# Outer Hadamard transform of W2: sixteen fp32 products in the first stage in place of GpSimd's butterflies beside the routed tiles

### What does this kernel compute?

```
x = x + fp8_product(layernorm(x), ctx)          # per batch, values rounded to fp8, amax over the whole tensor
x = x + shared_experts(ln(x)) + routed_top2(ln(x))   # 2 shared and 16 routed experts
x = x + attention(ln(x), ctx)                   # 16 heads
hidden = silu(x @ W1.T) * (x @ W3.T)            # width 2048
x = x + fwht(hidden) @ W2.T                     # Walsh-Hadamard transform along 2048
```

### What was edited?

The outer transform becomes 16 fp32 products of a 128 x 128 block matrix (eight copies of the Hadamard matrix of order 16 on the diagonal) with 128 x 512 tiles of W2, whose rows the host has reordered. They stand in the first phase: SyncE loads the tiles after the inputs of that phase through a ring of four, TensorE multiplies, ScalarE copies the results out of PSUM (eight before it waits for the scales, eight after the first two scalings), and SyncE stores them. GpSimd's butterflies, loads and stores go. The raw head weights are now allocated after the first phase's buffers are released. The last phase reads the scratch tensor by the same rows as before.

```diff
-W2_COLS = 64
-W2_CHUNKS = D // W2_COLS
-W2_EARLY = 2
+W2_TILES, W2_RING = FH // P, 4
...
+        outer = al.sb("outer", [P])
+        w2_raw = al.sb("w2_raw", [W2_RING, D])
+        w2_mixed = al.sb("w2_mixed", [W2_RING, D])
...
+            sp.dma_start(outer[:, :], consts[2]).then_inc(outer_in, 16)
+
+            def w2_load(i):
+                if i >= W2_RING:
+                    sp.wait_ge(w2_done, i - W2_RING + 1)
+                sp.dma_start(w2_raw[:, i % W2_RING, :], W2[i * P:(i + 1) * P, :]).then_inc(w2_in[i % W2_RING], 16)
+
+            for i in range(W2_RING):
+                w2_load(i)
+            for i in range(W2_TILES):
+                if i + W2_RING < W2_TILES:
+                    w2_load(i + W2_RING)
+                sp.wait_ge(w2_ready, i + 1)
+                sp.dma_start(W2_scratch[i * P:(i + 1) * P, :], w2_mixed[:, i % W2_RING, :]).then_inc(
+                    w2_stored[i % W2_RING], 16)
+            for i in range(W2_RING):
+                sp.wait_ge(w2_stored[i], 16 * (W2_TILES // W2_RING))
...
             act.activation(ident_bf[:, :], ident[:, :], ACT.Copy).then_inc(const_ready, 1)
+            def w2_out(tiles):
+                for i in tiles:
+                    act.wait_ge(w2_done, i + 1)
+                    if i >= W2_RING:
+                        act.wait_ge(w2_stored[i % W2_RING], 16 * (i // W2_RING))
+                    act.activation(w2_mixed[:, i % W2_RING, :], banks[i % TB][:, :], ACT.Copy).then_inc(w2_ready, 1)
+
+            w2_out(range(W2_TILES // 2))
             act.wait_ge(scale_ready, 1)
...
             scale_group(0, xn[:, 0:TB, :], 0)
             scale_group(1, raw[:, 0:TB, :], 1)
+            w2_out(range(W2_TILES // 2, W2_TILES))
             for b in range(B):
                 if b + 1 < B:
                     scale_group(2 * b + 2, xn[:, TB * b + TB:TB * b + 2 * TB, :], 0)
...
         @block.tensor
         def _(pe):
+            pe.wait_ge(outer_in, 16)
+            for i in range(W2_TILES):
+                pe.wait_ge(w2_in[i % W2_RING], 16 * (i // W2_RING + 1))
+                if i >= TB:
+                    pe.wait_ge(w2_ready, i - TB + 1)
+                pe.matmul(banks[i % TB][:, :], outer[:, :], w2_raw[:, i % W2_RING, :], start=True,
+                          stop=True).then_inc(w2_done, 1)
+            pe.wait_ge(w2_ready, W2_TILES)
             pe.wait_ge(const_ready, 1)
...
-            sp.wait_ge(w2_out, 16 * W2_CHUNKS)
             for i in range(Y_RING):
...
-            def butterfly_load(c):
-                if c > 0:
-                    pool.wait_ge(w2_out, 16 * c)
-                pool.dma_start(w2a[:, :, :], W2[c]).then_inc(w2_in, 16)
-
-            def butterfly(c, s):
-                src, dst = (w2a, w2b) if s % 2 == 0 else (w2b, w2a)
-                halves = lambda a, h: a.rearrange("p (n h s) d -> p n h (s d)", h=2, s=1 << s)[:, :, h, :]
-                if s > 0:
-                    pool.wait_ge(w2_step, 8 * c + 2 * s)
-                else:
-                    pool.wait_ge(w2_in, 16 * (c + 1))
-                pool.tensor_tensor(halves(dst, 0), halves(src, 0), halves(src, 1), ALU.add).then_inc(w2_step, 1)
-                pool.tensor_tensor(halves(dst, 1), halves(src, 0), halves(src, 1), ALU.subtract).then_inc(w2_step, 1)
-
-            def butterfly_store(c):
-                pool.wait_ge(w2_step, 8 * (c + 1))
-                pool.dma_start(W2_scratch[:, :, c * W2_COLS:(c + 1) * W2_COLS], w2a[:, :, :]).then_inc(w2_out, 16)
-
-            butterfly_load(0)
             for name in "qkvo":
                 head_weights.load(pool, name, 0)
...
-            for c in range(W2_EARLY):
-                for s in range(4):
-                    butterfly(c, s)
-                butterfly_store(c)
-                butterfly_load(c + 1)
-
-            W2_TILES = 7
-            for n in range(W2_TILES * (W2_CHUNKS - W2_EARLY) - 1):
-                pool.wait_ge(y_ready, n + 1)
-                c, step = W2_EARLY + n // W2_TILES, n % W2_TILES
-                if 0 < step < 5:
-                    butterfly(c, step - 1)
-                elif step == 5:
-                    butterfly_store(c)
-                elif step == 6:
-                    butterfly_load(c + 1)
...
-    W2_scratch = nc.dram_tensor("W2_outer_hadamard", (P, FH // P, D), F32, kind="Internal").ap()
+    W2_scratch = nc.dram_tensor("W2_outer_hadamard", (FH, D), F32, kind="Internal").ap()
...
+        retired = batch_product_phase(nc, x, ctx_in, bias, consts, W2, W2_scratch, x_res, ident, stats)
...
-        group_slices = {"1": W1, "3": W3, "2": W2_scratch.rearrange("p (g k) d -> g p k d", k=KG)}
+        group_slices = {"1": W1, "3": W3, "2": W2_scratch.rearrange("(p g k) d -> g p k d", k=KG, p=P)}
...
+    consts = np.stack([np.eye(128, dtype=np.float32), hadamard.astype(np.float32),
+                       np.kron(np.eye(P // W2_TILES), hadamard[:W2_TILES, :W2_TILES]).astype(np.float32)])
...
-    inputs["L1_ffn_W2"] = inputs["L1_ffn_W2"].T.reshape(FH // P, P, W2_CHUNKS, W2_COLS).transpose(2, 1, 0, 3)
+    inputs["L1_ffn_W2"] = inputs["L1_ffn_W2"].T.reshape(FH // P, P, D).transpose(1, 0, 2).reshape(FH, D)
```

More of the change, by code:

```diff
@@ L213, in vector_lo, with batch_product_phase @@
                               f32(xT_hi[:, :, c:c + P]), ALU.subtract).then_inc(self.lo_ready, 1)
-def batch_product_phase(nc, x, ctx_in, bias, consts, x_res, ident, stats):
+def batch_product_phase(nc, x, ctx_in, bias, consts, W2, W2_scratch, x_res, ident, stats):
     with ExitStack() as ctx:
@@ L242, in batch_product_phase @@
         const_in = al.sem("const_in")
+        outer_in = al.sem("outer_in")
+        w2_in = [al.sem(f"w2_in{c}") for c in range(W2_RING)]
+        w2_done, w2_ready = al.sem("w2_done"), al.sem("w2_ready")
+        w2_stored = [al.sem(f"w2_stored{c}") for c in range(W2_RING)]
         bias_in = al.sem("bias_in")
@@ L441, in batch_product_phase, with experts_phase @@
     return al.sems
-def experts_phase(nc, Wsh_up, Wsh_down, Wrt_up, Wrt_down, W_router, W2, W2_scratch, x_res, ident, stats, head_weights,
+def experts_phase(nc, Wsh_up, Wsh_down, Wrt_up, Wrt_down, W_router, x_res, ident, stats, head_weights,
                   y_dram, gate, slot, retired):
@@ L462, in experts_phase @@
         zeros = al.sb("zeros", [KD])
-        w2a = al.sb("w2a", [FH // P, W2_COLS])
-        w2b = al.sb("w2b", [FH // P, W2_COLS])
         probs = al.sb("probs", [NT, E_RT])
@@ L527, in experts_phase @@
         routed = al.sem("routed")
-        w2_in = al.sem("w2_in")
-        w2_step = al.sem("w2_step")
-        w2_out = al.sem("w2_out")
         exp_ready = al.sem("exp_ready")
@@ L1948, in build @@
         stats = RowStats(nc, ctx, x_res)
+        retired = batch_product_phase(nc, x, ctx_in, bias, consts, W2, W2_scratch, x_res, ident, stats)
         head_slices = {"q": Wq, "k": Wk, "v": Wv, "o": Wo.rearrange("(h p) (k n) -> h p k n", p=P, k=1)}
         head_weights = RawWeights(nc, ctx, {"q": [KD, HD], "k": [KD, HD], "v": [KD, 2 * HD], "o": [1, D]}, head_slices)
-        retired = batch_product_phase(nc, x, ctx_in, bias, consts, x_res, ident, stats)
-        retired = experts_phase(nc, Wsh_up, Wsh_down, Wrt_up, Wrt_down, W_router, W2, W2_scratch, x_res, ident, stats,
-                                head_weights, y_dram, gates, slots, retired)
+        retired = experts_phase(nc, Wsh_up, Wsh_down, Wrt_up, Wrt_down, W_router, x_res, ident, stats, head_weights, y_dram,
+                                gates, slots, retired)
         attention_phase(nc, ctxT, moved, x_res, ident, stats, head_weights, y_dram, gates, slots, retired)
-        group_slices = {"1": W1, "3": W3, "2": W2_scratch.rearrange("p (g k) d -> g p k d", k=KG)}
+        group_slices = {"1": W1, "3": W3, "2": W2_scratch.rearrange("(p g k) d -> g p k d", k=KG, p=P)}
         group_weights = RawWeights(nc, ctx, {"1": [KD, GH], "3": [KD, GH], "2": [KG, D]}, group_slices)
@@ L1974 @@
         hadamard = np.block([[hadamard, hadamard], [hadamard, -hadamard]])
-    consts = np.stack([np.eye(128, dtype=np.float32), hadamard.astype(np.float32)])
+    consts = np.stack([np.eye(128, dtype=np.float32), hadamard.astype(np.float32),
+                       np.kron(np.eye(P // W2_TILES), hadamard[:W2_TILES, :W2_TILES]).astype(np.float32)])
     inputs = dict(inputs)
```

### What does the profiler show before the change?

The page is one execution under the profiler, slowest core; times in us unless marked ns, Lnnn a source line. Parts: engine busy times, 40 slices in busy tenths (PEclk is TensorE's granted clock), DMA queues, the critical chain, the costliest instruction groups (busy, mean ns, idle before and its releaser), DMA issues. The chain is left out here.

```text
span 2196.9 us, 28789 instructions
## 1 busy us (share of the span) xinstructions
PE 1963.6 (89%) x9721; PEld 1633.4 (74%) x9721; DVE 1346.1 (61%) x2080; ACT 826.8 (38%) x1610; POOL 1042.5 (47%) x837
## 2 busy tenths in 40 slices
PE   0259988784999999999999999999979999999999
PEld 0147766673788888888888888888857788888887
DVE  7885488887677666666776666666666333333333
ACT  4233277772444444444544444444432111111111
POOL 2733635633676666566765666666543222102200
PEclk9869999997999999999999999999999999999999
DMA  4037499984566555556555555555541000000002
GB/s 173 0 118 290 166 320 366 363 312 144 177 184 177 158 148 160 165 148 175 157 162 164 148 160 167 152 149 166 140 121 48 29 29 29 10 19 29 0 1 77
DMA packets 163357, 313.11 MB, mean 143 GB/s; under 512 B 15680, under 2 KB 41024, under 8 KB 163264
## 3 DMA queue, kind: packets, MB, share of 16 engines
q1 hardware_dynamic: 145856, 253.18, 37.6%
q0 software_dynamic: 17408, 58.73, 8.2%
HBM read 203.33 MB, written 108.53 MB: 142 GB/s over the span
## 5 line engine op out<-in xcount | busy, mean ns | idle before, releaser
L1289 POOL TENSOR_TENSOR t_pT_lo<-t_pT_raw,t_pT_hi 128x512 fp32r<-128x512 f32 x256 | 327.3, 1300 | 245.2 <-ACT t_pT_hi L1380 243.4
L1475 DVE TENSOR_REDUCE t_sums<-t_score 128x1 f32<-128x512 f32 x256 | 169.8, 688 | 146.6 <-PE t_score L52 146.5
L1835 DVE TENSOR_TENSOR f_lin<-f_lin,f_silu 128x512 f32<-128x512 f32 x64 | 44.7, 699 | 287.0 <-PE f_lin L52 287.0
L1393 ACT ACTIVATE t_probs<-t_score,t_sums 128x512 f32<-128x512 f32 x256 | 175.0, 683 | 82.7 <-DVE t_sums L1475 67.5
L1465 DVE STREAM_TRANSPOSE t_blocks<-t_probs 128x512 f32<-128x512 f32 x256 | 172.7, 694 | 23.4 <-ACT t_probs L1393 23.1
L1760 POOL TENSOR_TENSOR f_w_hi<-w_raw,f_zeros 128x1024 fp32r<-128x1024 f32 x16 | 30.4, 1903 | 318.3 <-PE f_gate L52 314.8
L1457 DVE SCALAR_TENSOR_TENSOR x_res<-t_out,t_sums,x_res 128x512 f32<-128x512 f32 x256 | 179.2, 741 | 3.7 <-PE t_out L52 3.7
L1380 ACT ACTIVATE t_pT_hi<-t_pT_raw 128x512 fp32r<-128x512 f32 x256 | 160.3, 626 | 5.1 <-DMA t_pT_raw<-turned_blocks 5.1
L1793 ACT ACTIVATE f_silu<-f_gate 128x512 f32<-128x512 f32 x64 | 38.3, 598 | 303.9 <-PE f_gate L52 303.9
L52 PE MATMUL t_score<-t_wv_hi,t_cT_hi 128*128 128x256 f32 x512 | 144.9, 283 | 2.0 <-ACT t_probs L1393 2.0
L52 PE MATMUL t_score<-t_wv_hi,t_cT_lo 128*128 128x256 f32 x512 | 145.0, 283 | 0.0
(11 more groups left out here) (280 smaller groups left out, 6057.0 us busy)
## 6 DMA issues: line engine op xcount, KB each, us to landing
turned_blocks<-t_blocks SPq DMA_DIRECT2D x256, 256.0 KB, 3.6
t_pT_raw<-turned_blocks SPq DMA_DIRECT2D x256, 256.0 KB, 4.2
e_up_raw<-in_L_ffn_Wrt_up_dram SPq DMA_DIRECT2D x47, 512.0 KB, 7.1
e_down_raw<-in_L_ffn_Wrt_down_dram SPq DMA_DIRECT2D x47, 512.0 KB, 6.3
tokens_by_expert<-e_xg SPq DMA_DIRECT2D x1, 12032.0 KB, 41.1
e_xg<-tokens_by_expert SPq DMA_DIRECT2D x47, 256.0 KB, 6.7
outputs_by_expert<-e_y_out SPq DMA_DIRECT2D x47, 256.0 KB, 7.0
wq_raw<-in_L_xattn_Wq_dram POOLq DMA_DIRECT2D x32, 256.0 KB, 4.3
```

The source lines that it names most:

```text
L1289: pool.tensor_tensor(pT_lo[:, q], pT_raw[:, q], f32(pT_hi[:, q]), ALU.subtract).then_inc(p_ready, 1)
L1393: act.activation(probs[:, t % 2, :], score_bank[t][:, :], ACT.Exp, bias=neg_max[:, t:t + 1], accum_out=inv[:, p, t:t + 1]).then_inc(exp_re ...
L1475: dve.tensor_reduce(neg_max[:, t:t + 1], score_bank[t][:, :], AX.X, ALU.max, negate=True).then_inc(max_ready, 1)
L1835: dve.tensor_tensor(lin_bank[k][:, :], lin_bank[k][:, :], silu[:, k, :], ALU.mult).then_inc(mid_done, 1)
```

### How fast was the old version?

| what | value |
|---|---|
| median of 3 runs | 2198.23 us (2194.11 to 2199.01) |
| profiled execution, its time / its span | 2198.48 us / 2196.9 us |
| busy, share of the span | PE 89%, PEld 74%, DVE 61%, ACT 38%, POOL 47% |
| DMA packets under 512 B / all | 15680 / 163357 |
| 256 KB transfers, median from issue to landing | 3.6 us to 7.0 us |

### What happened to the run time?

Change in run time: -1.2%.

The changed kernel takes 2170.41 us (median of 4 runs, 2169.55 to 2172.51) against 2197.65 us (4 runs) for the kernel before: ratio 0.988, 95% interval 0.9863 to 0.9897. The spans of the two profiled runs are 2168.3 and 2196.9 us, 28.6 us apart.

The account below looks back on a forecast made before the run. The prediction took the routed tiles to be bound mostly by memory transfers. It summed 16 us gained there less 3 us for the first stage to 13 us, from 2198 to 2185 us, range 2174 to 2197.

Parts of the forecast that it names:

- 16 us from the tiles: Routed tiles: gain taken as 16 us, with the two TensorE waits together, 35 us, as the cap.
- 3 us for the first stage: First stage: first scaling 2 to 3 us late, second perhaps another microsecond; 3 us charged.
- lies beneath the same transfers and adds little of its own: Routed tiles: freeing VectorE of up to 20 us was taken as hidden under the transfers, adding little.
- a share of 1.03 of their time: Routed tiles, 300 to 400 us: queue share 1.03 at 371 GB/s, read as bound mostly by memory transfers.
- the upper bound of 20 us: Routed tiles: VectorE freed of up to 42 x 0.49 = 20 us by the shorter split of down weights.
- TensorE waited 12.4 us for that split: Routed tiles: down product's wait for VectorE's weight split, 12.4 us, part of the 35 us cap.
- 17 us, from 6.3 MB at 371 GB/s: Routed tiles: six W2 chunks, each 0.524 MB read and 0.524 MB written, leave the stretch; estimated 17 us.
- The idle 7.94 us of ScalarE: First stage: ScalarE idle 7.94 us before the scale; first eight copies need 4.8 us, probably stretched to about 10.
- The forecast's worst case: First stage ring serial, some 12 us per half, rounding slips 10 us, tiles return only 5 us: 2203 us; slower 0.08.
- the two early chunks before the routed tiles: Before the routed tiles: two W2 chunks beside TensorE-bound shared experts, counted for nothing.

### Why was the forecast right in direction and too small?

**The main cause.** The kernel gained 27 us because the 47 routed tiles take 186.5 us instead of 213.4. With the butterfly arithmetic alone put back they took 197.4 us (+10.9, kernel 2183.29 us); with the chunk transfers alone 202.6 us (+16.1, kernel 2187.33 us); with both 214.2 us (+27.7, kernel 2201.07 us), which is the kernel before to within 1 us. Both costs lay on the path, and they added up. Of the forecast's sum, 16 us from the tiles less 3 us for the first stage, the first term was mis-sized: it measured 26.9 us.

**The step that failed** was that VectorE's lengthening "lies beneath the same transfers and adds little of its own". The forecast had seen that the split of the down weights (VectorE's computing of their low part) took 1706 ns beside the butterflies against 1220 without, and had the upper bound of 20 us for it, but counted none of it, because the 16 DMA engines showed a share of 1.03 of their time. Measured, the butterfly arithmetic, which lengthens the split, cost the stage 10.9 us by itself and 11.6 us on top of the transfers (202.6 to 214.2 us). The forecast's own rows held a sign of it: TensorE waited 12.4 us for that split from 300 to 560 us. The split of the up weights was lengthened too, 1382 ns instead of 1226, which the bound left out. Two things were wrong in the reasoning.

- First, the share does not say that the transfers are the limit. With the arithmetic alone, no chunk moved, the queues carried 358 GB/s instead of the changed kernel's 380 over the same 160 us, and the share was still 1.02, with VectorE busy for 146.43 us.
- Second, the two costs do not meet in the same tiles. W2 was transformed in chunks of 64 columns, and each of the six chunks beside the routed tiles spread over seven tiles: the butterflies run in four, the store and the load act on the others. With the transfers alone put back, the three tiles at the store and the load came 5.13 us apart on average, and the four that follow, in which the butterflies would run, 4.02, no slower than in the changed kernel (4.11). With the arithmetic alone, the four tiles beside butterflies came 4.50 us apart and the other three 4.21. In the kernel before, tiles beside butterflies came about 4.45 us apart with VectorE busy throughout; tiles beside one chunk's store and load came 5.4 and 5.6 us apart. The transfers leave the butterflies' tiles as they were, so there is nothing there to hide the arithmetic beneath. 24 tiles at 0.40 us (4.45 less the changed kernel's mean of 4.05 over the whole stage) make 9.6 us, near the measured 10.9.

Nor can the queues work ahead while VectorE is late: a weight buffer is loaded again only after VectorE has split what it held. The queue's own waits from 290 to 450 us in the kernel before (total, times, longest):

```profile
SPq L591 <- DVE e_down_lo L945: 57.1, 31, 3.7
```

In the changed kernel the same waits come to 55.9 us, 39 times, 2.6 at the longest. So the row shows that the loads hang on the split, 1.8 us each time instead of 1.4; it is not a price.

The mechanism of the slower split is read from the order of time: with the arithmetic alone, a split of the down weights started at 357.55 us behind a GpSimd operation of 356.50 to 358.76, and ended 1.1 us after it. That split reads two operands from SBUF; the split that reads one of its operands from PSUM stayed at 683 ns, against 692 in the changed kernel. The Trainium skill, page "SBUF — State Buffer", section "Who interferes with whom", says that a VectorE instruction with two SBUF inputs contends with a GpSimd instruction that reads SBUF, and that the later one waits for the whole of the earlier. The trace agrees on both points: 2.30 us against 1.22, and an end 1.1 us after the end of the GpSimd operation.

**The transfers** were put at 17 us, from 6.3 MB at 371 GB/s; put back alone they cost 16.1 us of the stage. That number is less of a confirmation than it looks: stored in runs of 4 KB, the same bytes cost 12.2 us of the stage (kernel 2183.99 us against 2187.33, the intervals overlap), so the bytes seem to cost less than their share of the bandwidth and the 256 B pieces some 4 us more. The Trainium skill, page "DMA: Bandwidth & Descriptors", section "Why small descriptors are slow (HBM only)", gives a fixed cost per packet, 27% at 256 B; the stores landed in 8.3 us instead of 7.1, in that direction.

**The first stage**, where the new products stand, was charged 3 us. The first scaling started 1.9 us late and the routed tiles 1.8 us late. The idle 7.94 us of ScalarE took in most of the copies, as forecast. The forecast's worst case, a ring of four buffers that lets the copies through one by one and sets VectorE's rounding back by 10 us, did not come: the third scaling came 10 us later than before (62.65 against 52.41), since it stood behind the second eight copies, but the fifth only 2.1 us (77.50 against 75.40): VectorE took up what the third had scaled at 72.66 us instead of 70.56, after it had waited for GpSimd's rounding of the first group. Of the 1.9 us, 1.0 us came with the scale itself: GpSimd's maximum over the partitions, from which it is computed, started at 45.43 us instead of 44.45. Why was not traced.

**What stays open.** The phases after the routed tiles took 1696.4 us in the changed kernel's profile and 1699.9 in that of the kernel before; in the profiles of the four runs with parts put back 1697.0 to 1698.1. This part of the difference of the spans, 3.5 us, was not traced to anything in the change; with arithmetic and transfers both put back it is 1697.0, so they are not its cause. Nor was the effect of the two early chunks before the routed tiles: both parts put back cost 30.7 us of the kernel against 27.7 us of the stage. How the transfers' cost divides between bytes and pieces is not settled either.

### What carries over to other kernels?

A DMA share near 1 does not make the queues the only limit: look at the spacing of the tiles, and ask in which tiles each engine's extra work falls. Work on a side engine that is paced one step per tile can stay hidden only where the tiles that it falls on have slack in what it touches; if two costs fall on different tiles, as here, add them. Before counting idle GpSimd time as free, compare the duration of one form of VectorE instruction with and without a GpSimd operation beside it.

### What did the runs show of the hardware that was not expected?

A split of 128 x 1024 values on VectorE with both inputs in SBUF took 2.30 us instead of 1.22 when it started behind a GpSimd operation: the rest of that operation longer. GpSimd's operation of 128 x 512 values in turn took 2.26 us where it started behind such a split and 1.29 where none was under way at its start. Between 290 and 450 us the queues' share lay between 1.01 and 1.05 in all six profiles, at rates from 351 to 390 GB/s.
